# Cross attention in a decoder kernel: the head-spread copies of q and k move from GpSimd to ScalarE

**Profiler page.** The page is one execution under the profiler, slowest core; times in us unless marked ns, Lnnn a source line. Parts: engine busy times, 40 slices in busy tenths (PEclk is TensorE's granted clock), DMA queues, the critical chain, the costliest instruction groups (busy, mean ns, idle before and its releaser), DMA issues.

```text
span 775.1 us, 21780 instructions
## 1 busy us (share of the span) xinstructions
PE 697.6 (90%) x8604; PEld 460.6 (59%) x8604; DVE 590.6 (76%) x1454; ACT 416.6 (54%) x884; POOL 313.2 (40%) x513
## 2 busy tenths in 40 slices
PE   4799999988999985669999988999999999999995
PEld 4356665556666653236666645766666666666673
DVE  7757999986999985888787654577777777777765
ACT  2465656533444432537777764665666565656630
POOL 5236666654445542323545202233333333333230
PEclk9989999999999996579999999999999999999998
DMA  8200000000000000000000000000000000000000
GB/s 262 71 2 3 3 3 3 2 2 2 2 3 2 3 2 1 1 1 3 3 3 3 3 2 2 1 3 6 5 5 5 5 4 5 6 4 5 5 8 8
DMA packets 8648, 8.86 MB, mean 11 GB/s; under 512 B 1186, under 2 KB 7266, under 8 KB 8420
## 3 DMA queue, kind: packets, MB, share of 16 engines
q1 hardware_dynamic: 8548, 7.47, 3.1%
HBM read 6.42 MB, written 1.05 MB: 10 GB/s over the span
## 4 chain that ended last, share of the span: by engine, by line
PE 62%; DVE 28%; issue 5%; ACT 2%; POOL 2%; DMA 0%; SPq 0%; ACTq 0%; POOLq 0%; DVEq 0%
PE M L278 17%; PE sA L278 16%; PE OB L278 15%; PE sB L278 8%; DVE mx L1472 6%; DVE big L1442 4%; PE M L645 3%; DVE rden L1406 2%; DVE xn_all L1314 2%; DVE mm_hl L1479 2%; DVE fitr L1460 2%; PE M L722 1%; DVE big L1544 1%; DVE hmax L1547 1%; DVE mm_hl L1480 1%
## 5 line engine op out<-in xcount | busy, mean ns | idle before, releaser
L1472 DVE TENSOR_REDUCE mx<-sA 128x8 f32<-128x1024 f32 x64 | 78.0, 1219 | 17.1 <-PE sA L278 16.1
L882 ACT ACTIVATE probs<-sB 128x1024 f32<-128x1024 f32 x64 | 65.7, 1027 | 46.3 <-PE sB L278 45.2
L1104 POOL TENSOR_SCALAR rs<-mom 128x1 f32<-128x1 f32 (+1 forms) x100 | 19.4, 194 | 159.6 <-DVE mom L1311 154.0
L1239 POOL TENSOR_TENSOR big<-big,lr 128x512 f32<-128x512 f32 x48 | 48.7, 1043 | 70.2 <-ACT lr L1004 70.2
L278 PE MATMUL sB<-zz,qk 32*128 32x512 f32 x256 | 74.7, 657 | 0.0
L278 PE MATMUL sA<-zz,qk 32*128 32x512 f32 x256 | 74.6, 654 | 0.1
L278 PE MATMUL M<-lwkv,xcT 128*128 128x512 f32 x128 | 65.5, 613 | 0.0
L1108 POOL TENSOR_TENSOR rs<-rs,halves 128x1 f32<-128x1 f32 (+1 forms) x100 | 56.8, 568 | 8.3
L278 PE MATMUL OB<-probs,vz 128*32 128x128 f32 x1536 | 52.7, 278 | 3.4 <-DVE oT L1410 2.4
L864 ACT ACTIVATE probs<-big 128x1024 f32<-128x1024 f32 x32 | 33.7, 1054 | 35.6 <-DVE big L1442 35.6
L278 PE MATMUL OB<-probs,izero 128*32 128x128 f32 x1536 | 52.0, 277 | 0.0
(11 more groups left out here) (288 smaller groups left out, 1843.8 us busy)
## 6 DMA issues: line engine op xcount, KB each, us to landing
x_res<-x_dram SPq DMA_DIRECT2D x4, 256.0 KB, 4.0
wide_sb<-wide_in_dram SPq DMA_DIRECT2D x1, 1024.0 KB, 5.8
out_dram<-x_res SPq DMA_DIRECT2D x16, 64.0 KB, 1.5
lwkv<-l_wkv_dram SPq DMA_DIRECT2D x1, 512.0 KB
sqx_sb<-sq_x_dram SPq DMA_DIRECT2D x1, 384.0 KB, 6.5
rope_sb<-rope_in_dram SPq DMA_DIRECT2D x1, 320.0 KB, 9.0
sqd_sb<-sq_d_dram SPq DMA_DIRECT2D x1, 256.0 KB
lwq<-l_wq_dram SPq DMA_DIRECT2D x1, 256.0 KB
```

The lines of the kernel that those rows point to most:

```text
L882: a(half_of(probs_of(ph, c), u), sB[:, :].rearrange("p (h t) -> p h t", t=T), ACT.Exp, scale=SCALE)\
L1239: p.tensor_tensor(qkn[n % 2][:, k, :].rearrange("p (h e) -> p h e", e=LD), qkr[n % 2][:, k, :].rearrange("p (h e) -> p h e", e=LD), spanne ...
L1472: v.tensor_reduce(mx[hf][:, :], sA[:, :].rearrange("p (h t) -> p h t", t=T), AX.X, ALU.max)\
```

**Timings so far.**

| what | value |
|---|---|
| time, median of 3 runs | 771.44 us (769.99 to 771.79) |
| profiled execution, own time / span | 776.83 us / 775.1 us |
| cross attention, in the trace | about 170 to 300 us |
| 220 to 240 us: busy PE, DVE, ACT, POOL | 19.23, 18.74, 8.09, 9.35 us of 20 |
| granted TensorE clock, 220 to 240 us | 1.00 |
| GpSimd's two spread copies of an element | 2.04 us, for example 218.73 to 220.77 us |
| the bf16 cast of the maxima in the chain of waits | 0.8 us in every second unit, 0.17 us in the others |

**Computes.**

```python
q = apply_rope(layernorm(x) @ Wq.T)      # [16 elements, 16 heads, 128, 8]
k = apply_rope(ctx @ Wk.T)
v = ctx @ Wv.T
p = softmax(q @ k.T / sqrt(8))           # no mask
x = x + (p @ v) @ Wo.T
```

**Change tried.** GpSimd no longer makes the spread copies of cross attention. ScalarE makes them, each as four activations of type copy with a column of `head_of` as scale. They are issued at the end of `cross_attention(u)` on ScalarE: for element f = (u + 2) // 2, the spread k (slot 1) in even u and the spread q (slot 0) in odd u. The scores wait for the spread k of their element alone; the transposed scores wait for both, as before. Causal attention keeps its order and now calls the shared helper. GpSimd keeps the rotary addition.

```diff
--- before.py
+++ after.py
@@ -431,7 +431,7 @@
             def pair(ph, u, causal, before):
                 us, on_s, on_t = u + 1, 0 <= u + 1 < NU, 0 <= u < NU
                 if on_s:
-                    pe_until.wait_ge(ph + "_qkz", 2 * (us // 2) + (1 if causal else 2))
+                    pe_until.wait_ge(ph + "_qkz", 2 * (us // 2) + 1)
                     pe_until.wait_ge(ph + "_mx", us)
                     if us == 0:
                         pe_until.wait_ge(*before[0])
@@ -889,6 +889,18 @@
                     act_until.wait_ge(before, B if ph == "d" else B - 3 + f)
                 a(padded(vz[f % 4]), heads(src), ACT.Copy).then_inc(s_(ph + "_vz"), 1)
 
+            def masked(ph, f, i, src):
+
+                act_until.wait_ge(ph + "_S", 2 * (f - 2) + 2)
+                act_until.wait_ge(ph + "_ST", 2 * (f - 2) + 2)
+                if f < 2 and ph == "d":
+                    act_until.wait_ge("x_ST", NU)
+                if f < 2 and ph == "x":
+                    act_until.wait_ge("a_sp", NU - 2 + 2 * f)
+                for g in range(GH):
+                    last = a(qkz[f % 2][:, i, g, :], src, ACT.Copy, scale=head_of[:, g:g + 1])
+                last.then_inc(s_(ph + "_qkz"), 1)
+
             def cross_attention(u):
                 if 0 <= u < NU:
                     exps("x", u, "a_pv")
@@ -903,6 +915,10 @@
                     value_rows("x", f, M[0][:, 2 * T:3 * T], "a_pv")
                 if 0 <= u + 1 < NU:
                     shift_row("x", u + 1)
+                f, i = (u + 2) // 2, 1 - u % 2
+                if 0 <= f < B and u >= -2:
+                    act_until.wait_ge("x_rot", f + 1)
+                    masked("x", f, i, qk[f % 2][:, i, :])
 
             def hidden_layer():
                 act_until.wait_ge("b_scales", 1)
@@ -917,16 +933,6 @@
                         a(silu[c][0:m, :], BB[2 * c][0:m, :], ACT.Silu, scale=gscale[0:m, c:c + 1])\
                             .then_inc(s_("b_silu"), 1)
                 nc.scalar.preload_act_table_set("natural_log_exp_and_others")
-
-            def masked(f, i):
-
-                act_until.wait_ge("d_S", 2 * (f - 2) + 2)
-                act_until.wait_ge("d_ST", 2 * (f - 2) + 2)
-                if f < 2:
-                    act_until.wait_ge("x_ST", NU)
-                for g in range(GH):
-                    last = a(qkz[f % 2][:, i, g, :], M[0][:, (1 + i) * T:(2 + i) * T], ACT.Copy, scale=head_of[:, g:g + 1])
-                last.then_inc(s_("d_qkz"), 1)
 
             def reciprocals(c):
                 act_until.wait_ge("d_pv", c + 1)
@@ -959,7 +965,7 @@
                         reciprocals((u - 2) // 2)
                     f, i = (u + 3) // 2, u % 2
                     if 0 <= f < B and u >= -3:
-                        masked(f, i)
+                        masked("d", f, i, M[0][:, (1 + i) * T:(2 + i) * T])
                     first_latent(u)
 
             def l_exps(c, v):
@@ -1159,15 +1165,6 @@
                     if u - NU >= -5:
                         cross_attention(u - NU)
 
-            def masked(ph, f, before):
-                for i in range(2):
-                    pool_until.wait_ge(ph + "_S", 2 * (f - 2) + 2)
-                    pool_until.wait_ge(ph + "_ST", 2 * (f - 2) + 2)
-                    if f < 2:
-                        pool_until.wait_ge(before, NU if ph == "d" else NU - 2 + 2 * f)
-                    p.tensor_tensor(qkz[f % 2][:, i, :, :], repeated(qk[f % 2][:, i, :], GH), spanned(head_of, T),
-                                    ALU.mult).then_inc(s_(ph + "_qkz"), 1)
-
             def cross_attention(u):
                 if u % 2 == 0:
                     f = (u + 2) // 2
@@ -1176,8 +1173,6 @@
                         pool_until.wait_ge("x_ST", 2 * (f - 2) + 2)
                         p.tensor_tensor(qk[f % 2][:, :, :], rp[f % 2][:, :, 0, :], rp[f % 2][:, :, 1, :], ALU.add)\
                             .then_inc(s_("x_rot"), 1)
-                        pool_until.wait_ge("x_rot", f + 1)
-                        masked("x", f, "a_sp")
                     c = (u - 4) // 2
                     if 0 <= c < B:
                         rstd("x_mom", "x_rs", c + 1, mom[:, c, 1:2], (rs[:, c, 0:1], rs[:, c, 1:2]))
```

**Effect.** The kernel now needs 5.8% more time.

| | before | changed |
|---|---|---|
| time, median of 4 runs | 771.1 us (769.99 to 771.79) | 815.83 us (814.76 to 819.34) |
| ratio, 95% interval | | 1.0577 (1.0549 to 1.0604), slower |
| profiled execution, span | 775.1 us | 814.9 us |
| mean granted TensorE clock | 0.954 | 0.966 |

A forecast was written before the change was run, and what follows sets the result against it. The prediction took a loop through TensorE and VectorE in cross attention as the bound. From 771.4 us, less 4 for freeing GpSimd, plus 45 for ScalarE's copies and 27 for the clock, it forecast about 839 us, range 804 to 872 us.

The forecast's parts named there:

- The bound, a loop through TensorE and VectorE: Middle of cross attention: scores, row maxima, their split, their turning on TensorE, next scores bound the time, 7.06 us per element.
- The copies on the loop, 1.5 us in each unit: ScalarE's four spread copies, behind the turned maxima's copy, start the next score pair 1.5 us later; about 30 times, 45 us.
- What freeing GpSimd gives back, 4 us: VectorE's bf16 cast of the maxima shrinks without GpSimd's spread; about 0.25 us per element returns, some 4 us over 16.
- The faster outcome that the prediction named, 762 us: ScalarE copies done before the score pair needs them, the cast's 0.62 us per element all won: 762 us; faster, chance 0.03.
- The clock, 27 us: TensorE pauses some 1.4 us per unit, its clock low for part of most units: estimated 30 us, 27 in the sum.
- the 870 us of a clock that falls in every unit: Case in which TensorE's clock falls in every unit of cross attention: near 870 us.
- Its own case without the fall, 812 us: Case in which TensorE's clock stays up despite the pauses in cross attention: near 812 us.
- The total of 839 us: Whole kernel's forecast time, 771.4 - 4 + 45 + 27; slower, chance 0.95.
- The range: Whole kernel's forecast time lies from 804 to 872 us.

**Why the prediction was right on the direction and the loop, and wrong on the clock.**

**The main cause.** The changed kernel took 815.8 us against 771.1 (ratio 1.0577, 1.0549 to 1.0604) because ScalarE's four spread copies of each unit are queued behind its copy of that unit's turned maxima, and the next pair of score matmuls needs them. Those maxima are turned on TensorE immediately ahead of that pair, so the copies can't start before the pair would. With the same copies, all on ScalarE, moved within its own program (both spreads of an element in its even unit, k ahead of the turned maxima, q behind them but one unit before they are needed) the kernel took 771.25 us, ratio to before 1.0002 (0.9981 to 1.0023). So ScalarE's added 40.6 us of work and the form of the copies together cost no more than that interval, 0.2%; their place in the queue costs the rest.

**The bound, a loop through TensorE and VectorE: right, one branch short.** The prediction took scores, row maxima, split, turning, next scores as the loop, and a pair that started later did move everything behind it: an element grew from 7.06 to 10.23 us. A second branch runs beside the loop with little slack in the kernel before: TensorE's sums, VectorE's reciprocal and quotient, then the next row maxima in VectorE's order. It explains below what freeing GpSimd brought.

**The copies on the loop, 1.5 us in each unit: right, a little small.** The way from the start of the turning to the pair grew from 0.17 and 0.22 us to 1.98 and 1.91 us, 1.81 us more ahead of the pair that needs q and 1.69 us ahead of the one that needs k. The prediction had taken 1.12 us for four copies from their causal counterparts, which read from PSUM; here, reading from SBUF, four took 1.26 to 1.28 us (388 ns median for one, 364 there). The pair that needs q also started 0.26 us after the copies' end, the other one 0.05 us after it; what holds it there stays open.

**What freeing GpSimd gives back, 4 us: right inside the changed kernel, nothing by itself.** Without the spread copies on GpSimd the cast of the maxima on VectorE was forecast to shorten, and 0.25 us of that to come back in each element. The cast of the maxima took 0.79 us in every second unit beside GpSimd's spread and ended with it (220.80 and 220.77 us); without the spread it takes 0.17 us. The Trainium skill, page "SBUF — State Buffer", section "Who interferes with whom", says that a cast can enter a two-port mode of VectorE, which shares a port pair with GpSimd, and that whoever comes second waits for the whole instruction. The trace agrees in the cast's end, 0.03 us behind the spread's; the ports themselves show in no run here. In the changed kernel the way from pair to turning in even units shortened from 3.50 to 3.17 us, 0.33 us against the 0.25 forecast. But with GpSimd's spreads left out of the kernel before, and nothing added to ScalarE, the time was 771.86 us, ratio 0.9997 (0.9969 to 1.0026): the even unit won 0.37 us and the odd one lost 0.30 us to the second branch. There the row maxima started 1.75 us after the pair instead of 1.41 us, behind VectorE's reciprocal, which waits for TensorE's sums. The faster outcome that the prediction named, 762 us with the whole 0.62 us of each cast won, was therefore not to be had even with the copies hidden.

**The clock, 27 us: the step that failed.** The prediction argued from one pause of TensorE (idle around 179 us, a granted clock of 0.50 at 182 us) that pauses of 1.4 us in every unit would lower the clock. The pauses came, 1.66 and 1.73 us long, and the granted clock stayed 1.00 in every stretch from 200 to 320 us. So this term measured nothing. It was also loosely sized: the prediction estimated 30 us and added 27, and gave no working for the 870 us of a clock that falls in every unit. Its own case without the fall, 812 us, was 4 us off. The pieces as measured, in an element: 1.81 plus 1.69 less 0.33 is 3.17 us, and between the pairs 10.23 less 7.06 is 3.17 us. The total of 839 us was too high by 23 us: 27 us too high in this term and 4 us too low in the others together. The range held because it reached down to the case without a fall.

**The looser wait.** The change also let the scores wait for the spread of k alone, on which the prediction put no price. The kernel before with GpSimd making the k spread first and the scores waiting for it alone took 772.07 us, ratio 1.0008 (0.9984 to 1.0032). No cost or gain shows.

**What to carry to other kernels.**

When work moves to a less busy engine, read where it lands in that engine's queue: find the instruction ahead of it, what that one waits for, and when the consumer would have started; total spare time (8 of 20 us busy on ScalarE here) says nothing on that. With the same copies on the same engine, putting each spread just ahead of the turned maxima of its own unit brought 11 us (815.8 to 805.0), and putting both into the even unit, so that each was ready before its pair, brought 44.6 us (to 771.25). Freeing an engine is worth only what the chains behind it can take: here the shorter cast gave 0.37 us in one unit and a second branch took 0.30 us back in the next.

**What the runs showed of the hardware that was not expected.**

The granted clock does not follow the length of TensorE's pauses in a simple way. In the kernel before, one pause of 1.65 us ended at 180.30 us and the clock was 0.50 at 182 us; in the changed kernel 24 pauses of up to 1.9 us between 200 and 320 us left it at 1.00; with the copies ahead of the turned maxima in every unit there was one pause of 1.0 to 1.6 us in an element, and the clock fell in nine of 13 elements and not in the other four, one of which had a pause of 1.45 us. TensorE was busier there (8.20 of 10 us at a clock of 1.00, against 13.54 of 20 us in the changed kernel), and the clock averaged 0.83 from 220 to 240 us:

```profile
220.00:240.00 20.00, 16.91 (x224) 11.52 (x224) 12.22 (x28) 10.83 (x29) 2.75 (x7) 0.83 0.01 2
```

With twice the copies in the changed kernel, and so pauses of some 2.9 us in every unit, it was 0.50 from 242 to 246 us, behind a pause that ended at 241.53 us, and 0.68 to 0.80 over stretches of 20 us between 200 and 340 us. All these fit two levels, 0.50 and 1.00, and averages of them; the Trainium skill, page "TensorE: Matmul & The Clock Gate", section "What's actually happening", names them as 1.2 and 2.4 GHz. What picks the level between these cases stays open. A price for a fall is safer: from the pair of an even unit to the next turning TensorE took 6.01 us at 0.50 (with twice the copies) and 3.17 us at 1.00 (changed kernel).
